# The last two tiles of a feed-forward stage: h turned by TensorE instead of by transfers, the last tile scaled by two engines

## The chip, the cores and the metric

The kernel runs on one core of a Trainium2 chip. The metric is the device time of one execution in microseconds, the median of several runs. A core has TensorE (PE, matmuls; PEld is its weight load), VectorE (DVE), ScalarE (ACT), GpSimd (POOL) and SyncE (SP, which here issues transfers). Each engine takes its own instructions in program order, and they meet only in semaphores.

## What is computed

A block of a transformer over 8 batches of 256 rows of 256 numbers: cross attention with 16 heads and a residual, then a feed-forward part with quantised activations and ternary weights, and a residual. Cut to what matters here:

```python
def act_quant(x):
    scale = 127.0 / jnp.clip(jnp.max(jnp.abs(x), axis=-1, keepdims=True), EPS, None)
    q = jnp.clip(jnp.round(x * scale), -128.0, 127.0) / scale
    return x + jax.lax.stop_gradient(q - x)
def bitlinear(x, w):
    return act_quant(x) @ weight_quant(w).T
...
g = bitlinear(x, w_gate)
u = bitlinear(x, w_up)
h = jnp.square(jax.nn.relu(g)) * u
return bitlinear(h, w_down)
...
x = x + _L0_xattn_ref(_layernorm(x, axis=-1), ctx_1024, ctx_1024, mask_BxS2_ik0, ...)
x = x + _L0_ffn_ref(_layernorm(x, axis=-1), L0_ffn_w_gate, L0_ffn_w_up, L0_ffn_w_down)
```

h has 1024 columns. The row maximum of |h| sets the scale of a row, the scaled h is rounded to integers (exact in bf16), and these are multiplied by the ternary weights.

## The kernel before

The 2048 rows are 16 tiles of 128 rows. Loading, projections and attention fill the first 200 us; the feed-forward stage follows and overlaps the end of attention. The order of each engine is written out by hand. One tile t passes through these steps in the feed-forward stage:

- TensorE, `inner` (L1007): gate into PSUM banks 0 and 1, up into banks 2 and 3, four matmuls each; `turn_x` (L997) has turned the tile's input before.
- ScalarE, `rectify` (L752) and `square` (L758): relu of the gate, then its square. `xq_out` (L746) copies a turned input out of PSUM.
- VectorE, `hidden` (L1326): h = up times the square. `h_scale` (L1332 to L1338): the maximum of |h| over 1024 columns, and from it the scale and its reciprocal. Between the maximum and the scale stands `result(t - 4)` (L1345), the residual of the tile four before.
- ScalarE, `scale_h` (L765): h times the reciprocal plus a large constant, so that it is rounded, 128x1024.
- GpSimd, `h_integers` (L587): the constant is subtracted, and the integers are written as bf16 into `hq`, which has two slots.
- SP, `load_h_turned` (L427): a transposing transfer within the core turns the eight 128x128 blocks of `hq` into `hq_tr`, which has four slots.
- TensorE, `down` (L1017): eight matmuls of 128x256 into one of the banks 6, 7 and 4, three tiles behind the gate of the tile it works on (`body`), and the last three tiles after the loop.
- VectorE, `result` (L1345): the down product times its factor plus the residual, into one of four output slots; SP, `store` (L421): the store of it.

So a tile's h goes from VectorE through ScalarE, GpSimd and a transfer to TensorE, and the last tile's (tile 15) does so with nothing behind it. What a tile waits for stands in `down`:

```python
pe.wait_ge(hq_tr_loaded[t % HT_SLOTS], 16 * (t // HT_SLOTS + 1))
if t >= len(DOWN_BANKS):
    pe.wait_ge(y_ready, t + 1 - len(DOWN_BANKS))
```

Other lines that the rows name: L724, L655 and L702 are ScalarE's copies and scalings in earlier stages (L724 copies turned weights, bf16, out of PSUM; L655 scales with a pointer scale and a pointer bias); L462 is a GpSimd pass from f32 to bf16 and L1131 a VectorE scaling in the projections; L1210 is a VectorE copy of turned bf16 out of PSUM; L955 turns eight 128x128 bf16 blocks, L835 and L817 turn f32 blocks at the start of the program.

Of the kernel before, what the change touches and what calls it, by code (L numbers as in the profile page):

```python
# [18 lines left out]
BF16 = mybir.dt.bfloat16  # L19
I32 = mybir.dt.int32  # L20
ALU = mybir.AluOpType
ACT = mybir.ActivationFunctionType
AX_X = mybir.AxisListType.X

P = 128
B, S, E = 8, 256, 256
H, D = 16, 16
I = 1024
T = B * S
TILES = T // P  # L30
# [27 lines left out]
ROUND = 12582912.0  # L58
# [2 lines left out]
XQ_SLOTS = 4  # L61
HT_SLOTS, Y_SLOTS = 4, 4
X_BANK, DOWN_BANKS = 5, (6, 7, 4)
TURN_STEPS = (7, 8, 9, 10, 12, 13)
PAIR_OF_ONES = 1.00193786621093750

# [50 lines left out]
def build(nc, x, ctx, mask, Wq, bq, Wk, bk, Wv, bv, Wo, bo, Wg, Wu, Wd, out):  # L117
    with ExitStack() as stack:
# [3 lines left out]
        def sem(name):  # L122
            return stack.enter_context(nc.semaphore(name))
# [10 lines left out]
        def bank(n):  # L134
            return pairs[n // 2][:, (n % 2) * 512:(n % 2 + 1) * 512]
# [4 lines left out]
        identf = sb("identf", [P, P])  # L140
        identb = sb("identb", [P, P], BF16)
# [12 lines left out]
        round_col = sb("round_col", [P, 1])  # L154
# [45 lines left out]
        hs = sb("hs", [P, 3, TILES])  # L200
# [6 lines left out]
        hq = xn_flat[:, 0:1024].bitcast(BF16).rearrange("p (s n) -> p s n", s=2)  # L207
        hq_tr = [at.bitcast(BF16).rearrange("p (a e) -> p a e", a=I // P) for at in (
            xn_flat[:, 1024:1536], xn_flat[:, 1536:2048], split_flat[:, 5120:5632], split_flat[:, 5632:6144])]
# [3 lines left out]
        hid = q_stack[:, :, :, :].rearrange("p a b c -> p (a b c)").bitcast(F32)[:, 0:2 * I].rearrange("p (s n) -> p s n", s=2)  # L213
        h_round = k_stack[:, :, :, :].rearrange("p a b c -> p (a b c)").bitcast(F32)[:, 0:2 * I].rearrange("p (s n) -> p s n", s=2)
# [57 lines left out]
        xq_turned, xq_tr_ready = sem("xq_turned"), sem("xq_tr_ready")  # L272
        gate_done, up_done = sem("gate_done"), sem("up_done")
        relu_read, relu2_ready, hid_ready, h_scale_ready = sem("relu_read"), sem("relu2_ready"), sem("hid_ready"), sem("h_scale_ready")
        hq_tr_loaded = [sem(f"hq_tr_loaded{n}") for n in range(HT_SLOTS)]
        h_rounded, hq_ready = sem("h_rounded"), sem("hq_ready")
        down_done, y_ready = sem("down_done"), sem("y_ready")

        block = stack.enter_context(nc.Block())
# [46 lines left out]
        def _(sp):  # L326
# [18 lines left out]
            parts = {"k": k_parts, "q": q_parts}  # L345
# [62 lines left out]
            with sp.Fori(0, (STEPS_B - 4) // 4) as i:  # L408
                for c in range(4):
                    t = At(4 + c, i, 4)  # L410
# [15 lines left out]
                    sp.wait_ge(down_done, t + 1 - HT_SLOTS)  # L426
                sp.dma_start_transpose(hq_tr[t % HT_SLOTS][:, :, :], hq[:, t % 2, :]).then_inc(hq_tr_loaded[t % HT_SLOTS], 16)  # L427

            for t in range(TILES):
                load_h_turned(t)  # L430
                if t >= 4:
                    store(t - 4)
            for t in range(TILES - 4, TILES):
                store(t)
            for n in range(Y_SLOTS):
                sp.wait_ge(out_stored[n], 16 * (TILES // Y_SLOTS))
# [3 lines left out]
        def _(pool):  # L440
# [142 lines left out]
            def h_integers(t):  # L583
                pool.wait_ge(h_rounded, t + 1)
                if t >= 2:
                    pool.wait_ge(hq_tr_loaded[(t - 2) % HT_SLOTS], 16 * ((t - 2) // HT_SLOTS + 1))
                pool.tensor_scalar(hq[:, t % 2, :], h_round[:, t % 2, :], -ROUND, 1.0, ALU.add, ALU.mult).then_inc(hq_ready, 1)  # L587
                pool.tensor_scalar(out_factor[:, t:t + 1], hs[:, 1, t:t + 1], ln[:, YFACTOR, t:t + 1], 1.0, ALU.mult, ALU.mult).then_inc(factor_ready, 1)

            root(slice(0, EARLY), 1)  # L590
# [17 lines left out]
        def _(act):  # L608
# [117 lines left out]
            def step(s):  # L726
                for u in range(UNITS):
# [5 lines left out]
                    if u == 3 and s + 1 < STEPS_B:  # L733
                        max_out(At(s + 1))
                    if u == 4 and s % 2 == 0 and s in TURN_STEPS:
                        turned_ternary(TURN_STEPS.index(s))
                    if u == 7 and s % 2 == 1 and s in TURN_STEPS:
                        turned_ternary(TURN_STEPS.index(s))
                if s % 2 == 0 and 2 <= s <= STEPS_B - 4:
# [20 lines left out]
            def scale_h(t):  # L760
                s = t.mod(2)
                act.wait_ge(h_scale_ready, t.val(1, 1))
                if t.i is not None or t.c >= 2:
                    act.wait_ge(hq_ready, t.val(1, -1))
                act.activation(h_round[:, s, :], hid[:, s, :], ACT.Identity, bias=round_col[:, 0:1],  # L765
                               scale=hs[:, 2, bass.ds(t.val(), 1)]).then_inc(h_rounded, 1)

            def body(t, more=True):
# [17 lines left out]
            for t in (TILES - 2, TILES - 1):  # L786
                body(At(t), False)
            scale_h(At(TILES - 1))


        @block.tensor
        def _(pe):
# [128 lines left out]
            def turn_attn(b):  # L921
# [7 lines left out]
                if b.c >= 3:  # L929
                    pe.wait_ge(ffn_tr_ready, sum(at <= 2 * b.c + 2 for at in TURN_STEPS))  # L930
                for eh in range(EH):
# [13 lines left out]
            def turn_ternary(n):  # L945

                pe.wait_ge(w_ternary, n // 2 + 1)
                pe.wait_ge(x2_ready, (TURN_STEPS[n] - 1) // 2)
                if n >= 1:
# [50 lines left out]
            def inner(t, which, free, done):  # L1000
# [8 lines left out]
                                        start=(eh == 0), stop=(eh == EH - 1))  # L1009
                ins.then_inc(done, 1)  # L1010

            def down(t):
                pe.wait_ge(hq_tr_loaded[t % HT_SLOTS], 16 * (t // HT_SLOTS + 1))
                if t >= len(DOWN_BANKS):
                    pe.wait_ge(y_ready, t + 1 - len(DOWN_BANKS))
                for a in range(I // P):
                    ins = pe.matmul(bank(DOWN_BANKS[t % 3])[:, 0:E], hq_tr[t % HT_SLOTS][:, a, :], wd_tr[:, a, :],  # L1017
                                    start=(a == 0), stop=(a == I // P - 1))
                ins.then_inc(down_done, 1)
# [10 lines left out]
            for n in range(CHUNKS):  # L1030
# [5 lines left out]
                for t in range(CT):  # L1036
                    for eh in range(EH):
                        ins = pe.matmul(v_pair(n)[:, t * E:(t + 1) * E], c_tr[:, n, eh, t * P:(t + 1) * P], w_tr[:, W_V, eh, :],  # L1038
                                        start=(eh == 0), stop=(eh == EH - 1))
# [21 lines left out]
            pe.wait_ge(x2_ready, B)  # L1061
            for t in range(3, TILES):
                body(t)
            for t in range(TILES - 3, TILES):
                down(t)


        @block.vector
        def _(dve):
# [258 lines left out]
            def h_scale(t):  # L1328

                s = t.mod(2)  # L1330
                dve.wait_ge(hid_ready, t.val(1, 1))
                steps.did(dve.tensor_reduce(hs[:, 0, t.c:t.c + 1], hid[:, s, :], AX_X, ALU.max, apply_absolute_value=True))  # L1332
                if t.c >= 4:
                    result(t.c - 4)
                steps.settle()
                steps.did(dve.tensor_scalar(hs[:, 1, t.c:t.c + 1], hs[:, 0, t.c:t.c + 1], 1.0 / 127.0, ln[:, HFLOOR, t.c:t.c + 1], ALU.mult, ALU.max))
                steps.settle()
                dve.reciprocal(hs[:, 2, t.c:t.c + 1], hs[:, 1, t.c:t.c + 1]).then_inc(h_scale_ready, 1)  # L1338

            def result(t):  # L1340
                dve.wait_ge(down_done, t + 1)
                dve.wait_ge(factor_ready, t + 1)
                if t >= Y_SLOTS:
                    dve.wait_ge(out_stored[t % Y_SLOTS], 16 * (t // Y_SLOTS))
                dve.scalar_tensor_tensor(y_out[t % Y_SLOTS], bank(DOWN_BANKS[t % 3])[:, 0:E], out_factor[:, t:t + 1],  # L1345
                                         x_all[:, t, :], ALU.mult, ALU.add).then_inc(y_ready, 1)
# [18 lines left out]
            h_scales(slice(EARLY, TILES))  # L1365
            for t in range(8, TILES):
                body(t)
            for t in range(TILES - 4, TILES):
                result(t)


# [19 lines left out]
```

## Time and profile before

| | |
|---|---|
| median of 3 runs | 269.12 us (268.97 to 270.81) |
| time of the profiled execution | 271.15 us |
| its span, first to last instruction | 269.4 us |
| mean granted TensorE clock over the span | 0.968 |
| busy: TensorE, VectorE, ScalarE, GpSimd | 237.8, 208.1, 177.2, 122.0 us |

The span is one execution taken by the hardware profiler. A row of the timeline is a start, a duration, an engine, a line of the kernel and what it did; several instructions of a kind are merged into one row with their count, and brackets tell how long the engine idled before and what ended that. The tiles are named by their memory, so `hq` appears as xn, `hq_tr` as xn or split, h as q_stack and the rounded h as k_stack. The granted clock is 1.00 at the full level (2.4 GHz) and 0.50 at the lower one (1.2 GHz).

### The profile page before, as it was taken

What the parts mean: (1) busy time and instruction counts of PE and PEld (TensorE: products, weight loads), DVE (VectorE), ACT (ScalarE), POOL (GpSimd) and SP (SyncE); (2) the same over time, 40 slices, a digit from 0 to 9 for tenths busy, and PEclk for the clock granted to TensorE, in tenths of its full rate; (3) what the DMA queues carried; (4) which work ended last, traced back from release to release, by engine and by line L of the source; (5) the groups of instructions that cost most, each with busy time, mean ns of one, the idle gap of its engine ahead of it and who ended that gap; (6) DMA issues with size and microseconds to landing.
All of it is one profiled execution on the core that took longest, in us unless ns stands there. A gap on an engine that the chain in (4) does not pass through costs nothing.

```text
span 269.4 us, 5450 instructions
## 1 busy us (share of the span) xinstructions
PE 237.8 (88%) x1780; PEld 145.7 (54%) x1780; DVE 208.1 (77%) x408; ACT 177.2 (66%) x293; POOL 122.0 (45%) x209
## 2 busy tenths in 40 slices
PE   7899899899699999999999999988895983998832
PEld 6555456676355756566666665654552541454421
DVE  0599987879687697887879778696568898889961
ACT  2485846002599877576876957777558997599940
POOL 9311354530201265475864322235815799467330
PEclk9999999999999999999999999999999899599995
DMA  6894868899724433333332334000001624246444
GB/s 225 271 311 147 267 167 234 250 320 298 271 64 117 121 97 93 94 99 101 103 110 75 108 88 120 1 4 2 2 0 39 61 61 117 73 104 120 117 117 136
DMA packets 61722, 34.37 MB, mean 128 GB/s; under 512 B 20848, under 2 KB 61440, under 8 KB 61696
## 3 DMA queue, kind: packets, MB, share of 16 engines
q1 hardware_dynamic: 59808, 32.73, 43.6%
q10 hardware_dynamic: 1888, 1.32, 1.5%
q8 instruction: 14, 0.23, 0.4%
q14 instruction: 12, 0.10, 0.1%
HBM read 21.31 MB, written 8.39 MB: 110 GB/s over the span
## 4 chain that ended last, share of the span: by engine, by line
PE 54%; DVE 13%; ACT 11%; POOL 8%; issue 8%; DMA 4%; POOLq 0%; SPq 0%; ACTq 0%
PE banks L891 9%; PE banks L904 9%; PE banks L868 8%; PE banks L829 5%; PE banks L941 5%; PE banks L1007 4%; PE banks L1038 4%; ACT k_stack L765 3%; ACT split L702 3%; POOL split L462 3%; DVE neg_max L1182 2%; PE banks L917 2%; POOL xn L587 2%; DVE rest L1140 2%; DVE q_stack L1326 2%
## 5 line engine op out<-in xcount | busy, mean ns | idle before, releaser
L702 ACT ACTIVATE split<-banks 128x512 f32<-128x512 f32 x128 | 72.5, 594 | 42.2 <-PE banks L891 41.7
L1182 DVE TENSOR_REDUCE neg_max<-banks 128x2 f32<-128x512 f32 x128 | 84.2, 685 | 18.6 <-PE banks L868 17.7
L891 PE MATMUL banks<-q_stack,k_stack 99*128 99x256 bf16 x256 | 49.1, 275 | 4.2 <-DMA q_stack<-max_parts 2.0
L868 PE MATMUL banks<-k_stack,q_stack 97*128 97x256 bf16 x256 | 49.1, 272 | 2.1 <-DVE neg_max L1182 1.5
L1007 PE MATMUL banks<-c_tr,c_in 128*128 128x512 bf16 x128 | 36.5, 413 | 9.7 <-DVE q_stack L1326 8.0
L904 PE MATMUL banks<-split,xn 128*32 128x256 f32 x512 | 34.3, 385 | 0.7 <-ACT split L702 0.7
L891 PEld LDWEIGHTS banks<-q_stack,k_stack 99*128 99x128 bf16 x256 | 19.8, 98 | 24.7 <-ACT split L702 13.9
L868 PEld LDWEIGHTS banks<-k_stack,q_stack 97*128 97x128 bf16 x256 | 24.1, 98 | 9.4 <-DVE neg_max L1182 3.7
L587 POOL TENSOR_SCALAR xn<-k_stack 128x1024 bf16<-128x1024 f32 x16 | 16.7, 1046 | 24.3 <-ACT k_stack L765 24.3
L481 POOL TENSOR_SCALAR neg_parts<-neg_max 128x16 bf16<-128x16 f32 x16 | 3.3, 205 | 49.2 <-DVE neg_max L1182 49.2
L1007 PEld LDWEIGHTS banks<-c_tr,c_in 128*128 128x128 bf16 x128 | 11.4, 104 | 24.0 <-DVE q_stack L1326 9.4
L462 POOL TENSOR_SCALAR split<-rest 128x512 bf16<-128x512 f32 x16 | 12.1, 761 | 26.5 <-DVE rest L1140 26.3
L1326 DVE TENSOR_TENSOR q_stack<-banks,xn_tr 128x1024 f32<-128x1024 f32 x16 | 19.5, 1221 | 5.0 <-ACT xn_tr L758 4.1
L765 ACT ACTIVATE k_stack<-q_stack,round_col,hs 128x1024 f32<-128x1024 f32 x16 | 19.7, 1231 | 2.0 <-DVE hs L1338 1.9
L904 PEld LDWEIGHTS banks<-split,xn 128*32 128x32 f32 x512 | 13.4, 109 | 13.0 <-issue 5.9
L1332 DVE TENSOR_REDUCE hs<-q_stack 128x1 f32<-128x1024 f32 x16 | 19.5, 1220 | 0.6
L758 ACT ACTIVATE xn_tr<-c_tr 128x1024 f32<-128x1024 f32 x16 | 16.9, 1057 | 0.5
L1038 PE MATMUL banks<-w_tr,c_tr 128*128 128x256 f32 x64 | 16.5, 380 | 0.0
L752 ACT ACTIVATE c_tr<-banks 128x1024 f32<-128x1024 f32 x16 | 16.2, 1014 | 0.3 <-PE banks L1007 0.2
L829 PE MATMUL banks<-c_tr,w_tr 128*128 128x512 f32 x32 | 14.5, 597 | 1.9 <-DVE rest L1140 1.0
L941 PE MATMUL banks<-w_tr,c_in 128*128 128x256 f32 x64 | 15.2, 380 | 0.0
L829 PE MATMUL banks<-xn_tr,w_tr 128*128 128x512 f32 x32 | 14.5, 596 | 0.0
(136 smaller groups left out, 393.3 us busy)
## 6 DMA issues: line engine op xcount, KB each, us to landing
k_parts<-split SPq DMA_DIRECT2D x8, 384.0 KB, 3.4
k_stack<-k_parts SPq DMA_DIRECT2D x16, 192.0 KB
k_stack<-k_parts SPq DMA_DIRECT2D x48, 64.0 KB
q_parts<-split SPq DMA_DIRECT2D x8, 384.0 KB, 4.1
q_stack<-q_parts SPq DMA_DIRECT2D x16, 192.0 KB
q_stack<-q_parts SPq DMA_DIRECT2D x48, 64.0 KB
out_x<-c_in SPq DMA_DIRECT2D x16, 128.0 KB, 2.0
c_in<-in_ctx SPq DMA_DIRECT2D x3, 512.0 KB, 7.4
```

What stands on the lines that cost most here:

```text
L587: pool.tensor_scalar(hq[:, t % 2, :], h_round[:, t % 2, :], -ROUND, 1.0, ALU.add, ALU.mult).then_inc(hq_ready, 1)
L702: act.activation(probs[:, u, :], bank(2 + u % 2), ACT.Exp, scale=SCALE).then_inc(exp_done, 1)
L765: act.activation(h_round[:, s, :], hid[:, s, :], ACT.Identity, bias=round_col[:, 0:1], scale=hs[:, 2, bass.ds(t.val(), 1)]).then_inc(h_rou ...
L829: ins = pe.matmul(bank(4 + 2 * (j % 2) + oh), w_tr[:, w, eh, oh * P:(oh + 1) * P], src[:, eh, :], start=(eh == 0), stop=(eh == EH - 1))
L868: ins = pe.matmul(bank(max_bank(s, u))[:, k * S:(k + 1) * S], q_stack[0:K_MAX, slot, h, qt * P:(qt + 1) * P], k_stack[0:K_MAX, slot, h, :] ...
L891: ins = pe.matmul(bank(2 + u % 2)[:, k * S:(k + 1) * S], k_stack[0:K_EXP, slot, h, kt * P:(kt + 1) * P], q_stack[0:K_EXP, slot, h, :], sta ...
L904: ins = pe.matmul(bank(4)[32 * h4:32 * h4 + 32, hg * S:(hg + 1) * S], v_aug[:, vslot, kt, half * HH + hg * 4 + h4, :], probs[:, 4 * hg + 2 ...
L941: ins = pe.matmul(bank(7)[:, qt * E:(qt + 1) * E], attn_tr[:, eh, qt * P:(qt + 1) * P], w_tr[:, W_O, eh, :], start=(eh == 0), stop=(eh == ...
L1007: ins = pe.matmul(bank(2 * which + n), xq_tr[:, t.mod(2), eh, :], wgu_tr[:, eh, which * I + n * 512:which * I + (n + 1) * 512], start=(eh ...
L1038: ins = pe.matmul(v_pair(n)[:, t * E:(t + 1) * E], c_tr[:, n, eh, t * P:(t + 1) * P], w_tr[:, W_V, eh, :], start=(eh == 0), stop=(eh == EH ...
L1182: dve.tensor_reduce(neg_max[:, s.mod(2), u // 4, 2 * (u % 4):2 * (u % 4) + 2], bank(max_bank(s, u)).rearrange("p (k n) -> p k n", k=2), AX ...
L1326: dve.tensor_tensor(hid[:, s, :], pairs[1][:, :], relu2[:, s, :], ALU.mult).then_inc(hid_ready, 1)
```

## The change

It touches tiles 14 and 15 (`TAIL` is 14).

- SP issues no transposing transfer for tiles 14 and 15; after tile 13's it only issues stores.
- TensorE turns these tiles' `hq` with matmuls against the identity, eight blocks each, into PSUM: tile 14 into bank 0, tile 15 into bank 1 (low blocks 0 to 3) and into bank 5 (high blocks 4 to 7). `down` of these tiles waits for copies instead of transfers.
- ScalarE copies tile 14's eight blocks and tile 15's low four out of PSUM into `hq_tr`; VectorE copies tile 15's high four.
- Tile 15's scaling and rounding is halved: ScalarE and GpSimd do columns 0 to 511, VectorE does columns 512 to 1023 in two passes.
- In tile 15's `h_scale` the residual of tile 11 moves from between the maximum and the scale to behind the reciprocal; VectorE's order of the rest is written out anew.
- TensorE runs six turns of an f32 identity, whose result nobody reads, between tile 12's and tile 13's `down`.

```diff
+TAIL = TILES - 2
+TAIL_TURNS = 6
...
 (SP)
-            for t in range(TILES):
+            for t in range(TAIL):
                 load_h_turned(t)
                 if t >= 4:
                     store(t - 4)
-            for t in range(TILES - 4, TILES):
+            for t in range(TAIL - 4, TILES):
                 store(t)
...
 (GpSimd, h_integers)
-                pool.tensor_scalar(hq[:, t % 2, :], h_round[:, t % 2, :], -ROUND, 1.0, ALU.add, ALU.mult).then_inc(hq_ready, 1)
+                own = slice(0, I // 2 if t == TILES - 1 else I)
+                pool.tensor_scalar(hq[:, t % 2, own], h_round[:, t % 2, own], -ROUND, 1.0, ALU.add, ALU.mult).then_inc(hq_ready, 1)
...
 (ScalarE, scale_h)
-                act.activation(h_round[:, s, :], hid[:, s, :], ACT.Identity, bias=round_col[:, 0:1],
+                own = slice(0, I // 2 if t.c == TILES - 1 else I)
+                act.activation(h_round[:, s, own], hid[:, s, own], ACT.Identity, bias=round_col[:, 0:1],
...
 (ScalarE, at the end)
             scale_h(At(TILES - 1))
+            act.wait_ge(last_turned, 1)
+            act.wait_ge(down_done, TAIL + 1 - HT_SLOTS)
+            act.activation(hq_tr[TAIL % HT_SLOTS].rearrange("p a e -> p (a e)"), bank(0).bitcast(BF16), ACT.Identity).then_inc(last_copied, 1)
+            act.wait_ge(last_turned, 2)
+            act.wait_ge(down_done, TILES - HT_SLOTS)
+            act.activation(hq_tr[(TILES - 1) % HT_SLOTS][:, 0:4, :].rearrange("p a e -> p (a e)"), bank(1).bitcast(BF16)[:, 0:I // 2],
+                           ACT.Identity).then_inc(last_copied, 1)
...
 (TensorE)
+            def turn_h(t, parts, to, done):
+                for a in parts:
+                    ins = pe.transpose(bank(to).bitcast(BF16)[:, a * P:(a + 1) * P], hq[:, t % 2, a * P:(a + 1) * P], identb[:, :])
+                ins.then_inc(done, 1)
+
+            def run_idle(count):
+                for _ in range(count):
+                    pe.transpose(bank(0)[:, 0:P], identf[:, :], identf[:, :])
+
             def down(t):
-                pe.wait_ge(hq_tr_loaded[t % HT_SLOTS], 16 * (t // HT_SLOTS + 1))
+                if t < TAIL:
+                    pe.wait_ge(hq_tr_loaded[t % HT_SLOTS], 16 * (t // HT_SLOTS + 1))
+                else:
+                    pe.wait_ge(last_copied, t - TAIL + 1)
+                if t == TILES - 1:
+                    pe.wait_ge(high_copied, 1)
...
-            for t in range(TILES - 3, TILES):
-                down(t)
+            pe.wait_ge(relu_read, TILES)
+            run_idle(TAIL_TURNS)
+            down(TAIL - 1)
+            pe.wait_ge(hq_ready, TAIL + 1)
+            turn_h(TAIL, range(8), 0, last_turned)
+            pe.wait_ge(high_ready, 1)
+            pe.wait_ge(xq_tr_ready, TILES)
+            turn_h(TILES - 1, range(4, 8), X_BANK, high_turned)
+            pe.wait_ge(hq_ready, TILES)
+            turn_h(TILES - 1, range(4), 1, last_turned)
+            down(TAIL)
+            down(TILES - 1)
...
 (VectorE, h_scale)
-                if t.c >= 4:
+                if 4 <= t.c < TILES - 1:
                     result(t.c - 4)
...
 (VectorE, at the end)
-            for t in range(TILES - 4, TILES):
+            last, high = (TILES - 1) % 2, slice(I // 2, I)
+            result(TILES - 5)
+            dve.wait_ge(h_scale_ready, TILES)
+            dve.wait_ge(hq_ready, TILES - 2)
+            dve.tensor_scalar(h_round[:, last, high], hid[:, last, high], hs[:, 2, TILES - 1:TILES], ROUND, ALU.mult, ALU.add).then_inc(high_rounded, 1)
+            dve.wait_ge(high_rounded, 1)
+            dve.wait_ge(hq_tr_loaded[(TILES - 3) % HT_SLOTS], 16 * ((TILES - 3) // HT_SLOTS + 1))
+            dve.tensor_scalar(hq[:, last, high], h_round[:, last, high], ROUND, None, ALU.subtract).then_inc(high_ready, 1)
+            result(TILES - 4)
+            dve.wait_ge(high_turned, 1)
+            dve.wait_ge(down_done, TILES - HT_SLOTS)
+            dve.tensor_copy(hq_tr[(TILES - 1) % HT_SLOTS][:, 4:8, :].rearrange("p a e -> p (a e)"),
+                            bank(X_BANK).bitcast(BF16)[:, I // 2:I]).then_inc(high_copied, 1)
+            for t in range(TILES - 3, TILES):
                 result(t)
```

TensorE at the end of the program, before: the up product of tile 15 (L1007), then `down` of tiles 12 to 15 (L1017), each behind its transfer.

```order
L1007 MATMUL banks<-c_tr,c_in 128x512 [waits hid_ready]
L1007 MATMUL banks<-c_tr,c_in 128x512 x3
L1017 MATMUL banks<-c_tr,xn 128x256 [waits y_ready,hq_tr_loaded0]
L1017 MATMUL banks<-c_tr,xn 128x256 x7
L1017 MATMUL banks<-c_tr,xn 128x256 [waits y_ready,hq_tr_loaded1]
L1017 MATMUL banks<-c_tr,xn 128x256 x7
L1017 MATMUL banks<-c_tr,split 128x256 [waits y_ready,hq_tr_loaded2]
L1017 MATMUL banks<-c_tr,split 128x256 x7
L1017 MATMUL banks<-c_tr,split 128x256 [waits y_ready,hq_tr_loaded3]
L1017 MATMUL banks<-c_tr,split 128x256 x7
```

TensorE in the same place after the change, from tile 12's `down` on (now L1045; L1033 are the idle turns, L1028 the turns of h).

```order
L1045 MATMUL banks<-c_tr,xn 128x256 [waits y_ready,hq_tr_loaded0]
L1045 MATMUL banks<-c_tr,xn 128x256 x7
L1033 MATMUL banks<-identf 128x128 [waits relu_read]
L1033 MATMUL banks<-identf 128x128 x5
L1045 MATMUL banks<-c_tr,xn 128x256 [waits y_ready,hq_tr_loaded1]
...
L1028 MATMUL banks<-identb,xn 128x128 [waits hq_ready]
L1028 MATMUL banks<-identb,xn 128x128 x7
L1028 MATMUL banks<-identb,xn 128x128 [waits xq_tr_ready,high_ready]
...
L1028 MATMUL banks<-identb,xn 128x128 [waits hq_ready]
...
L1045 MATMUL banks<-c_tr,split 128x256 [waits y_ready,last_copied]
L1045 MATMUL banks<-c_tr,split 128x256 x7
L1045 MATMUL banks<-c_tr,split 128x256 [waits y_ready,high_copied,last_copied]
```

The turns of both tiles stand behind tile 13's `down`, and tile 14's `down` stands behind all turns of tile 15.

VectorE at the end of the program, before: the maximum of tile 15 (L1332), the residual of tile 11 (L1345), the scale and its reciprocal (L1336, L1338), and the residuals of tiles 12 to 15.

```order
L1332 TENSOR_REDUCE hs<-q_stack 128x1 [waits hid_ready]
L1345 SCALAR_TENSOR_TENSOR c_in<-banks,out_factor,x_all 128x256 [waits out_stored3,factor_ready,down_done]
L1336 TENSOR_SCALAR hs<-hs,ln 128x1 [waits dve_steps]
L1338 RECIPROCAL hs<-hs 128x1 [waits dve_steps]
L1345 SCALAR_TENSOR_TENSOR c_in<-banks,out_factor,x_all 128x256 [waits out_stored0,factor_ready,down_done]
```

VectorE there after the change (L1370 the maximum, L1374 and L1376 the scale and its reciprocal, L1383 a residual, L1410 and L1413 the two passes over the high half, L1417 the copy).

```order
L1370 TENSOR_REDUCE hs<-q_stack 128x1 [waits hid_ready]
L1374 TENSOR_SCALAR hs<-hs,ln 128x1 [waits dve_steps]
L1376 RECIPROCAL hs<-hs 128x1 [waits dve_steps]
L1383 SCALAR_TENSOR_TENSOR c_in<-banks,out_factor,x_all 128x256 [waits out_stored3,factor_ready,down_done]
L1410 TENSOR_SCALAR k_stack<-q_stack,hs 128x512 [waits hq_ready,h_scale_ready]
L1413 TENSOR_SCALAR xn<-k_stack 128x512 [waits hq_tr_loaded1,high_rounded]
L1383 SCALAR_TENSOR_TENSOR c_in<-banks,out_factor,x_all 128x256 [waits out_stored0,factor_ready,down_done]
L1417 COPY split<-banks 128x512 [waits down_done,high_turned]
```

The residual of tile 11 now follows the reciprocal, and two passes and a copy stand among the residuals.

## Rows read from the trace of the kernel before

**Rows 1.** The page's first line.

```profile
span 269.4 us, 5450 instructions
```

**Rows 2.** Chain of waits, 252 to 270 us: start, length, what.

```profile
261.99 2.73 DMA split<-xn
...
264.76 1.90 PE banks L1017 x8
```

**Rows 3.** Timeline, 252 to 270 us: start, length, engine, line, operation, idle before.

```profile
255.39 1.04 PE L1017 MATMUL banks<-c_tr,xn 128*128 128x256 bf16 x8
...
257.62 1.22 DVE L1332 TENSOR_REDUCE hs<-q_stack 128x1 f32<-128x1024 f32 x1
...
258.24 1.05 PE L1017 MATMUL banks<-c_tr,xn 128*128 128x256 bf16 x8 [1.82 <-DMA xn<-xn]
...
259.39 0.16 DVE L1338 RECIPROCAL hs<-hs 128x1 f32<-128x1 f32 x1
259.50 0.88 DVE L1345 SCALAR_TENSOR_TENSOR c_in<-banks,out_factor,x_all 128x256 f32<-128x256 f32 x2
259.59 1.24 ACT L765 ACTIVATE k_stack<-q_stack,round_col,hs 128x1024 f32<-128x1024 f32 x1 [1.89 <-DVE hs L1338]
...
260.91 1.05 POOL L587 TENSOR_SCALAR xn<-k_stack 128x1024 bf16<-128x1024 f32 x1 [1.84 <-ACT k_stack L765]
...
261.63 1.10 PE L1017 MATMUL banks<-c_tr,split 128*128 128x256 bf16 x8 [2.34 <-DMA split<-xn]
...
266.69 0.48 DVE L1345 SCALAR_TENSOR_TENSOR c_in<-banks,out_factor,x_all 128x256 f32<-128x256 f32 x1 [3.44 <-PE banks L1017]
```

**Rows 4.** Stretches: length, then PE, PEld, DVE, ACT, POOL busy, clock, DMA share, GB/s.

```profile
2.00:4.00 2.00, 2.00 (x10) 1.95 (x10) 0.00 (x0) 0.00 (x0) 2.00 (x1) 1.00 0.80 265
...
262.00:262.50 0.50, 0.50 (x7) 0.36 (x4) 0.00 (x0) 0.00 (x0) 0.21 (x1) 0.99 0.00 0
262.50:263.00 0.50, 0.23 (x2) 0.00 (x0) 0.23 (x1) 0.00 (x0) 0.00 (x0) 0.50 0.00 0
```

**Rows 5.** Timeline, 197 to 225 us: a tile with no residual behind its maximum.

```profile
207.74 1.22 DVE L1332 TENSOR_REDUCE hs<-q_stack 128x1 f32<-128x1024 f32 x1
...
209.24 0.16 DVE L1338 RECIPROCAL hs<-hs 128x1 f32<-128x1 f32 x1
```

**Rows 6.** Groups by line and shape, ScalarE: busy us, mean ns of one, idle before.

```profile
L765 ACT ACTIVATE k_stack<-q_stack,round_col,hs 128x1024 f32<-128x1024 f32 x16 | 19.7, 1231 | 2.0 <-DVE hs L1338 1.9
...
L724 ACT ACTIVATE c_tr<-banks 128x1024 bf16<-128x1024 bf16 x6 | 6.0, 1007 | 0.0
...
L746 ACT ACTIVATE c_in<-banks 128x256 bf16<-128x256 bf16 x14 | 5.2, 372 | 6.2 <-PE banks L997 6.1
...
L655 ACT ACTIVATE xn<-x_all,ln 128x256 f32<-128x256 f32 x8 | 4.3, 591 | 1.3 <-DVE ln L1124 1.3
```

**Rows 7.** Lines L462, L1131, L1210: shortest/median/longest ns, first and last start us.

```profile
L462 POOL TENSOR_SCALAR split<-rest x16: 620/622/1169, 16.8 to 46.5; 128x512 bf16<-128x512 f32 x16
...
L1131 DVE TENSOR_SCALAR xn<-x_all,ln x8: 400/407/710, 14.6 to 32.6; 128x256 f32<-128x256 f32 x8
...
L1210 DVE COPY c_in<-banks x2: 280/285/290, 189.1 to 197.1; 128x256 bf16<-128x256 bf16 x2
```

**Rows 8.** Timeline, PE alone: turns at four places of the program.

```profile
1.95 2.40 PE L835 MATMUL banks<-identf 128*128 128x128 f32 x10 [1.95 <-POOL identb L449]
...
6.55 1.04 PE L817 MATMUL banks<-identf,c_in 128*128 128x128 f32 x8
...
148.51 0.62 PE L955 MATMUL banks<-identb,wgu_q 128*128 128x128 bf16 x8
...
230.99 0.42 PE L997 MATMUL banks<-identb,c_in 128*128 128x128 bf16 x2
```

**Rows 9.** L427, the transposing transfers: from issue to landing, all sixteen.

```profile
DMA to landing us min/median/max: 2.7/2.7/4.7
```

More of the change, by code:

```diff
@@ L276, in build @@
         h_rounded, hq_ready = sem("h_rounded"), sem("hq_ready")
+        high_rounded, high_ready = sem("high_rounded"), sem("high_ready")
+        last_turned, high_turned = sem("last_turned"), sem("high_turned")
+        last_copied, high_copied = sem("last_copied"), sem("high_copied")
         down_done, y_ready = sem("down_done"), sem("y_ready")
```

## The prediction

> **What bounds the kernel now.** I read first the page's span, then the chain of waits, then the timeline of the last 14 us, then the granted clock there. The profiled execution spans 269.4 us [rows 1] and took 271.15 us with what lies around the span; the median of the runs is 269.12 us. The sum below is a difference inside the span, so I take it from the median unchanged.
>
> All that the change touches lies behind 255 us. The reader is to see in the chain [rows 2] that the end belongs to one tile, the last one (tile 15): its transfer that turns h takes 2.73 us, then eight matmuls of the down projection take 1.90 us. The timeline [rows 3] gives the whole of it: VectorE takes the maximum of |h| from 257.62, the reciprocal starts at 259.39, ScalarE scales from 259.59 (1.24 us), GpSimd makes integers from 260.91 (1.05 us), the transfer is issued at 261.99, the matmuls run from 264.76 to 266.66 and VectorE's last result starts at 266.69. After that come only the store and the end, 2.7 us which the change leaves alone. TensorE meanwhile waits: after tile 12's matmuls (255.39 + 1.04) it runs tile 13's at 258.24 and tile 14's at 261.63, each just after a transfer, and idles in between. Its granted clock is 0.99 until 262.5 and 0.50 from there [rows 4], the lower of the two levels (1.2 GHz); so tile 15's eight matmuls take 1.90 us where tile 13's took 1.05 at 2.4 GHz.
>
> **The change, part by part.** I follow tile 15 from 257.62; nothing ahead of that moves on any engine but SP.
>
> *result(11) behind the reciprocal.* Today the residual of tile 11 stands between the maximum and the scale. Where it does not stand there, the reciprocal starts 1.50 us after the maximum's start (207.74 to 209.24, [rows 5]); here it is 1.77. So the reciprocal starts at 259.12 and ScalarE, 0.20 later as now, at 259.32. Gain 0.27.
>
> *Half on ScalarE and GpSimd.* ScalarE's same form on 1024 elements takes 1231 ns, the line with two pointer operands on 256 elements 591 ns [rows 6]: 0.833 ns for an element, so 512 take about 0.80 us, to 260.12. GpSimd follows 0.08 later, at 260.20; its row of exactly this shape (128x512, f32 to bf16) has a median of 622 ns and a longest of 1169 [rows 7]. I take 0.62: low half ready at 260.82. Gain so far 261.96 - 260.82, or 1.14.
>
> *The other half on VectorE.* Its residual of tile 11 runs first (0.44 us, half of the 0.88 for two at 259.50, [rows 3]), from 259.23 to 259.67. Then two passes over 128x512 for which the trace has no row. The nearest, a scaling with two pointers of 128x256, takes 400 ns at best [rows 7]: one pass is at least that and at most twice that. I take 0.55 each, nearer to the bottom since the fixed part is paid once: with 0.05 for the wait between them, the high half is ready at 260.82 too. Bounds 260.5 and 261.35. Behind these passes on VectorE stand the residuals of tiles 12 to 15; of these only 15's is late for anything.
>
> *Turns and copies for transfers.* Two transfers and two issues on SP go. Tile 14: TensorE turns it right behind tile 13's matmuls, from 259.25; eight bf16 turns take 0.62 us [rows 8], to 259.9. ScalarE is busy until 260.12, then copies 128x1024 bf16 out of PSUM in 1.01 us [rows 6], to 261.15. That is earlier than the transfer (261.6) and no longer what ends last. Tile 15: TensorE starts its two times four turns at 260.87, to 261.49. ScalarE's copy of 512 lies between 372 ns for 256 and 1007 for 1024, 0.58 on the line through them, from 261.54 to 262.12. VectorE's copy of the other four blocks costs more than the 285 ns of 256 elements and less than 0.57; it starts at about 261.3, behind the residual of tile 12, and is done by 261.9, so it is covered by ScalarE's. In TensorE's order tile 14's matmuls come in between: eight with a step of 0.11 us, from 261.35, so tile 15's can start at 262.24 at the earliest, about where the copies end. At the full clock they end 1.05 later, at 263.29, against 266.66: 3.37 less.
>
> Split up, that is 0.27 from the order on VectorE, 0.87 from the halves, 0.85 from the clock (1.90 to 1.05), and the rest, 1.38, from the transfer: 2.80 us between GpSimd's end and the matmuls becomes 1.42. Against it I set 0.2 for the two halves disturbing each other (below). **Sum: 3.15 us less.**
>
> *Idle turns.* Six f32 turns stand between tile 12's and tile 13's matmuls, where TensorE idles from 256.43 to 258.24. Ten at the start of the program took 2.40 us [rows 8], so six take at most 1.44 and fit; cost nothing. If that cover went, at most 1.44 would stand before tile 13, and 14's turns would be late by as much. The wait ahead of them, for the reading of the last gate product, is over by then.
>
> *Stores.* SP no longer holds tiles 10 and 11's stores behind transfers. They go out earlier, next to tile 13's transfer, and this can delay its landing: between 0 and the 2.0 us by which the longest landing exceeds the median [rows 9]. I take 0, as one store already runs beside each transfer now.
>
> *The two halves at once.* GpSimd's and VectorE's passes overlap from 260.2 to 260.8. Where GpSimd's 128x512 form and VectorE's 128x256 scaling ran in the same stretch, the longest of the first is 1169 ns and of the second 710, against 622 and 407 in the median [rows 7]. So they do disturb each other, by 0.3 to 0.55 us when the whole is overlapped; here part is, and I take 0.2. The Trainium skill speaks against the split here: its GPSIMD Engine Reference, section 8 (Key points), says that GpSimd shares its SBUF interfaces with VectorE and contends with VectorE instructions that use two ports or read two SBUF inputs. The longest rows fit that; by the rule alone the halves would run one after the other and the time would be 266.3.
>
> **The rivals.** (1) *The clock falls before the last matmuls.* For it: it fell at 262.5 after TensorE had idled 2.3 us [rows 3, 4], and much of its new work is turns. If it falls at the same moment, tile 15's matmuls end at about 264.1: 2.5 less, 266.6. If it falls before tile 15's turns, these take about 1.1 (two at the lower level took 0.42, [rows 8]), tile 14's matmuls 1.7 and tile 15's 1.9: to 265.5, 1.2 less, 267.9. Against it: from 258.24 TensorE now has work for most of the time. And at the start, when it had done nothing but turns, ten of them took 2.40 us and later eight of the same shape took 1.04 [rows 8]: by these durations turns alone raised it, although the granted clock's own row already reads 1.00 there [rows 4]. The Trainium skill says otherwise (TensorE: Matmul & The Clock Gate, Part 4: PE-mode transpose): a transpose does not count as busy in the same way, and the full clock does not engage on it. By that the idle turns do nothing and the fall at 262.5 stays, 266.6. The rows at the start do not agree, so I give this rival 0.22.
>
> (2) *The split halves hold each other up in full*: VectorE's passes at 0.8 us each or GpSimd's at 1.17. The turns of tile 15 then start near 261.4 and the matmuls end at 263.85: 2.8 less, 266.3. Chance 0.15.
>
> (3) *Slower: tile 13 holds up all turns.* TensorE takes its work strictly in order, and both tiles' turns now stand behind tile 13's matmuls, which wait for the last transfer, now beside two stores. If that lands after 4.7 us instead of 2.7 [rows 9], tile 13's matmuls start at 260.2, after an idle stretch long enough for the lower clock: 1.9 to 262.1, 1.1 of turns to 263.2, the copy to 264.25 while tile 15 is turned, 1.7 and 1.9 of matmuls to 267.85. That is 1.2 later than now, 270.3. It decides from a landing of about 3.5 us on. Against it: the median of sixteen is 2.7. Chance 0.03.
>
> **How the numbers follow.** Forecast 269.12 - 3.15 = 266.0, chance 0.60; the rivals have 0.22, 0.15 and 0.03. With VectorE's passes at the bottom and no disturbance the matmuls end at 263.05, 265.5; two of the runs of before lie 0.15 apart, so the low end is 265.3. The high end takes in rival 2 and the near half of rival 1: 267.1. One per cent, about what a measurement of this kernel can tell from no change, is 2.7 us, or 266.4. Faster by over 1%: nearly all of the forecast and two thirds of rival 2, 0.66. Slower by over 1%: only a landing later than any row, 0.02. Within 1%: 0.32.
>
> **What would show it.** After: no transfer behind 256 us; ScalarE's 128x512 scaling near 0.80 us and 0.27 us earlier; eight turns of tile 14 right behind tile 13's matmuls; tile 15's matmuls starting near 262.2 and taking 1.05 at a granted clock of 1.00. It is wrong if the clock is 0.50 in that stretch, if the turns of tile 15 start later than 261.4, or if tile 13's matmuls start later than 258.5.

## The result and the profile after

The change takes 266.18 us in the median (265.12 to 266.83, 4 runs) against 269.92 for the kernel before in its runs of both sessions. The ratio is 0.9878 with a 95% interval of 0.9839 to 0.9916, or 3.3 us less. Run once more beside the experiments it gave 0.9863 (0.9828 to 0.9899). All ratios are of executions in the fast state; one of the six of that second run (269.72 us) and one of the ten of *passes first* (269.40 us) were in the slower one and are left out.

The profiled spans differ by more, 269.4 and 264.6 us. Part of that is no effect of the change: tile 15's maximum of |h|, ahead of which the instructions are the same but for six idle turns and one earlier store, starts at 257.62 in the one execution [rows 3] and at 256.20 in the other, and between 254.70 and 256.77 in all that follow here. So below I measure from that start: *the tail* runs from it to the end of the span. It is 269.4 - 257.62, or 11.78 us before, and 264.6 - 256.20, or 8.40 after: 3.38 less. Each tail is that of one execution.

The timeline of the kernel after, from tile 15's maximum on (start, length, engine, line, operation, idle before and what ended it):

```profile
254.84 0.82 PE L1033 MATMUL banks<-identf 128*128 128x128 f32 x6
...
256.20 1.22 DVE L1370 TENSOR_REDUCE hs<-q_stack 128x1 f32<-128x1024 f32 x1
...
256.83 1.05 PE L1045 MATMUL banks<-c_tr,xn 128*128 128x256 bf16 x8 [1.18 <-DMA xn<-xn]
...
257.70 0.17 DVE L1376 RECIPROCAL hs<-hs 128x1 f32<-128x1 f32 x1
...
257.72 0.61 PE L1028 MATMUL banks<-identb,xn 128*128 128x128 bf16 x8
257.81 0.48 DVE L1383 SCALAR_TENSOR_TENSOR c_in<-banks,out_factor,x_all 128x256 f32<-128x256 f32 x1
257.90 0.81 ACT L772 ACTIVATE k_stack<-q_stack,round_col,hs 128x512 f32<-128x512 f32 x1 [1.63 <-DVE hs L1376]
258.21 0.48 DVE L1410 TENSOR_SCALAR k_stack<-q_stack,hs 128x512 f32<-128x512 f32 x1
258.62 1.00 ACT L798 ACTIVATE split<-banks 128x1024 bf16<-128x1024 bf16 x1
258.73 0.43 DVE L1413 TENSOR_SCALAR xn<-k_stack 128x512 bf16<-128x512 f32 x1
258.80 0.83 POOL L593 TENSOR_SCALAR xn<-k_stack 128x512 bf16<-128x512 f32 x1 [1.16 <-ACT k_stack L772]
...
259.21 0.87 PE L1028 MATMUL banks<-identb,xn 128*128 128x128 bf16 x8 [0.89 <-DVE xn L1413]
...
259.65 0.43 DVE L1417 COPY split<-banks 128x512 bf16<-128x512 bf16 x1
...
259.92 1.91 PE L1045 MATMUL banks<-c_tr,split 128*128 128x256 bf16 x16
...
260.12 0.60 ACT L801 ACTIVATE split<-banks 128x512 bf16<-128x512 bf16 x1 [0.49 <-PE banks L1028]
...
261.87 0.48 DVE L1383 SCALAR_TENSOR_TENSOR c_in<-banks,out_factor,x_all 128x256 f32<-128x256 f32 x1 [0.39 <-PE banks L1045]
```

The reader is to see where tile 15's path runs now. The reciprocal starts 1.50 us after the maximum (1.77 before), ScalarE's half takes 0.81, GpSimd's 0.83, and the sixteen matmuls of tiles 14 and 15 run without a gap from 259.92. Between GpSimd's end (259.63) and tile 15's matmuls lay 2.80 us; now it is 1.15. The sixteen matmuls end at 261.83 and the last eight need 1.05 of that, so tile 15's start at 260.78. The turns' merged row (259.21, eight) holds the high four behind VectorE and the low four behind GpSimd.

The stretches of the kernel after (columns as in [rows 4]) show the clock that the last matmuls had:

```profile
261.00:262.00 1.00, 0.83 (x8) 0.49 (x6) 0.61 (x2) 0.00 (x0) 0.00 (x0) 1.00 0.38 131
262.00:263.00 1.00, 0.00 (x0) 0.00 (x0) 0.35 (x1) 0.00 (x0) 0.00 (x0) 1.00 0.38 131
```

It stays at 1.00 (2.4 GHz) to the last matmul, where before it fell to 0.50 at 262.5 [rows 4].

### The profile page after: what moved, and what is told of

Same layout as the page of the kernel before. It is cut to its first block, busy times and chain, and to the rows that moved or that the text cites. A ratio compares the mean times of both kernels' runs of the same rounds, so it can differ in the third digit from the quotient of the medians.

```text
span 264.6 us, 5501 instructions
## 1 busy us (share of the span) xinstructions
PE 237.6 (90%) x1802; PEld 146.5 (55%) x1802; DVE 209.5 (79%) x411; ACT 177.9 (67%) x295; POOL 121.4 (46%) x209
## 4 chain that ended last, share of the span: by engine, by line
PE 44%; DVE 16%; ACT 11%; POOL 9%; issue 8%; SPq 4%; DMA 4%; ACTq 1%; POOLq 0%
PE banks L918 9%; PE banks L905 9%; PE banks L882 7%; PE banks L1066 4%; PE banks L955 4%; PE banks L1021 4%; ACT k_stack L772 4%; DVE rest L1178 3%; DMA bq_col<-in_L_xattn_bq 3%; SPq L364 3%; POOL split L467 3%; DVE split L1185 3%; POOL xn L593 3%; ACT split L708 2%; PE banks L931 2%
## 5 line engine op out<-in xcount | busy, mean ns | idle before, releaser
L593 POOL TENSOR_SCALAR xn<-k_stack 128x1024 bf16<-128x1024 f32 (+1 forms) x16 | 16.5, 1030 | 23.7 <-ACT k_stack L772 23.7
L772 ACT ACTIVATE k_stack<-q_stack,round_col,hs 128x1024 f32<-128x1024 f32 (+1 forms) x16 | 19.3, 1204 | 1.8 <-DVE hs L1376 1.6
L1370 DVE TENSOR_REDUCE hs<-q_stack 128x1 f32<-128x1024 f32 x16 | 19.5, 1220 | 0.6
```

Of the source, the lines that this page charges most:

```text
L593: pool.tensor_scalar(hq[:, t % 2, own], h_round[:, t % 2, own], -ROUND, 1.0, ALU.add, ALU.mult).then_inc(hq_ready, 1)
L772: act.activation(h_round[:, s, own], hid[:, s, own], ACT.Identity, bias=round_col[:, 0:1], scale=hs[:, 2, bass.ds(t.val(), 1)]).then_inc(h ...
```

## The experiments

All are edits of the kernel after, except the fill of turns, which is one of the kernel before. Their results:

| run | start of the maximum | span | tail | ratio of times (95%) |
|---|---|---|---|---|
| kernel before | 257.62 | 269.4 | 11.78 | 1 |
| the change | 256.20 | 264.6 | 8.40 | 0.9878 (0.9839 to 0.9916) |
| the change again | 255.06 | 263.4 | 8.34 | 0.9863 (0.9828 to 0.9899) |
| no idle turns | 255.18 | 263.5 | 8.32 | 0.9865 (0.9822 to 0.9908) |
| residual put back | 256.77 | 265.2 | 8.43 | 0.9890 (0.9847 to 0.9933) |
| passes first | 255.03 | 263.2 | 8.17 | 0.9888 (0.9849 to 0.9927) |
| GpSimd held back | 254.70 | 263.4 | 8.70 | one execution, 265.19 us |
| no halves | 256.00 | 266.9 | 10.90 | 0.9919 (0.9888 to 0.9950) |
| no halves, filled | 255.07 | 264.3 | 9.23 | 0.9894 (0.9837 to 0.9950) |
| transfers put back | 255.30 | 266.2 | 10.90 | 0.9983 (0.9956 to 1.0010) |
| before, filled | 255.25 | 266.1 | 10.85 | 0.9975 (0.9949 to 1.0001) |
| five blocks and three | 255.66 | 263.8 | 8.14 | 0.9855 (0.9818 to 0.9893) |

By the times alone only *transfers put back* and *before, filled* stand apart from the change; the intervals of all others overlap with its own. What the other experiments say, they say by the tail and the rows of one execution each.

**The change again.** 

> The change once more, beside the others. My theory: the saving is fixed, 3.4 us of tail, whatever the rest of the run does: tail 8.3 to 8.5 and a ratio near 0.988. Rival: part of it hangs on where in the run the clock falls, and the tail moves by 0.5 us or more from execution to execution.

8.34 us of tail, the same path. Between these two executions the saving doesn't move, although the maximum starts 1.14 us apart.

**No idle turns.**

```diff
-TAIL_TURNS = 6
+TAIL_TURNS = 0
```

> The change without its six idle turns. 'Tail' is the time from the start of tile 15's maximum of |h| on VectorE to the end of the span: 11.78 us before, 8.40 with the change. My theory: TensorE has nothing to do between tile 12's and tile 13's matmuls, so the idle turns cost nothing, and without them the turns of h and the matmuls alone keep the granted clock at 1.00 to the last matmul: tail 8.3 to 8.5, the sixteen matmuls at the end in 1.9 us. Rival: it is the idle turns that hold the clock; then it reads 0.50 within the last matmuls, these take 2.4 to 3.5 us and the tail is 8.9 to 9.9.

The tail is 8.32 us, and the last matmuls, as the timeline of this run shows, keep their time:

```profile
256.73 0.61 PE L1028 MATMUL banks<-identb,xn 128*128 128x128 bf16 x8
...
258.90 1.91 PE L1045 MATMUL banks<-c_tr,split 128*128 128x256 bf16 x16
```

So the idle turns cost nothing and, in this execution, brought nothing: the turns of h and the matmuls alone hold the clock.

**Before, filled.**

```diff
+            pe.wait_ge(relu_read, TILES)
+            for t, count in ((TILES - 3, 8), (TILES - 2, 14), (TILES - 1, 14)):
+                for _ in range(count):
+                    pe.transpose(bank(0)[:, 0:P], identf[:, :], identf[:, :])
-            for t in range(TILES - 3, TILES):
                 down(t)
```

> The kernel before with nothing but idle f32 turns added: 8, 14 and 14 of them ahead of the matmuls of tiles 13, 14 and 15, while TensorE waits for the transfers. It tells what turns do to the clock. My theory (turns count as work): the granted clock stays 1.00 to the last matmul, tile 15's eight matmuls take 1.05 instead of 1.90 us, tail 10.8 to 11.0 us instead of 11.78. Rival, the page's rule that a transpose does not count as busy: the clock falls to 0.50 ahead of tile 15's matmuls as before, these take 1.9 us, tail 11.7 to 11.9.

The timeline and one stretch of this run:

```profile
260.11 1.69 PE L1067 MATMUL banks<-identf 128*128 128x128 f32 x14
...
262.37 1.05 PE L1017 MATMUL banks<-c_tr,split 128*128 128x256 bf16 x8 [0.58 <-DMA split<-xn]
```

```profile
262.00:263.00 1.00, 0.63 (x6) 0.57 (x7) 0.00 (x0) 0.00 (x0) 0.00 (x0) 1.00 0.78 264
```

Nothing differs from before but the turns, and tile 15's matmuls take 1.05 us at a granted clock of 1.00 instead of 1.90 at 0.50. Turns held the clock here. The Trainium skill's sentence that a transpose does not count as busy in the same way and does not engage the full clock (TensorE: Matmul & The Clock Gate, Part 4: PE-mode transpose) does not agree with that: here the measurement decides. By itself the fill is worth 0.93 us of tail, and 0.9975 in time, too little to be told from no change with certainty.

**Transfers put back.**

```diff
-            for t in range(TAIL):
+            for t in range(TILES):
+                if t == TILES - 1:
+                    sp.wait_ge(high_ready, 1)
                 load_h_turned(t)
...
-            act.wait_ge(last_turned, 1)
...
-            turn_h(TAIL, range(8), 0, last_turned)
...
```

> The change with the transfers of tiles 14 and 15 put back in place of turns and copies; the two halves, VectorE's order and the six idle turns stay. My theory: tile 15's integers are there 3.45 us after the maximum's start, the transfer takes 2.75 from there, and the matmuls follow at the lower clock, since TensorE idles around tile 14's matmuls again: 1.9 us, and 2.75 to the end: tail 10.7 to 11.0 us. Rival: six idle turns hold the clock through this stretch: granted clock 1.00, last eight matmuls in 1.05 us, tail 9.9 to 10.2. Second rival: the transfers were hidden in the main, the gain came from halves and order: tail below 9.2.

Tail 10.90 us; the timeline of this run:

```profile
257.90 0.83 POOL L595 TENSOR_SCALAR xn<-k_stack 128x512 bf16<-128x512 f32 x1 [1.16 <-ACT k_stack L774]
...
259.29 1.89 PE L1035 MATMUL banks<-c_tr,split 128*128 128x256 bf16 x8 [2.31 <-DMA split<-xn]
...
261.56 1.89 PE L1035 MATMUL banks<-c_tr,split 128*128 128x256 bf16 x8 [0.38 <-DMA split<-xn]
```

```profile
260.00:261.00 1.00, 1.00 (x6) 0.51 (x4) 0.00 (x0) 0.00 (x0) 0.00 (x0) 0.50 1.15 259
```

Both sets of matmuls run at the lower clock (0.50), six idle turns ahead of tile 13 notwithstanding. From GpSimd's end (258.73) to tile 15's matmuls it takes 2.83 us, against 1.15 after the change. Turning on TensorE is thus worth about 1.68 us for the way and 0.84 for the clock; the tails differ by 2.50. Without it the other parts are worth 0.88 of tail, and 0.9983 in time, which can't be told from no change.

**No halves.** ScalarE and GpSimd take all of tile 15.

```diff
-                own = slice(0, I // 2 if t == TILES - 1 else I)
+                own = slice(0, I)
...
-            dve.tensor_scalar(h_round[:, last, high], ...
-            dve.tensor_scalar(hq[:, last, high], ...
...
-            pe.wait_ge(high_ready, 1)
+            pe.wait_ge(hq_ready, TILES)
```

> The change with tile 15 scaled by ScalarE and rounded by GpSimd whole; the turns, the copies and the order of VectorE's residuals stay. My theory: ScalarE takes 1.23 instead of 0.81 us, GpSimd 1.05 instead of 0.83, and all eight turns follow instead of four (0.23 more): tail 9.2 to 9.35 us. Rival: the matmuls of tile 14 can use the time, and ScalarE's copy of tile 14 was the bound in any case: tail below 8.8.

Neither: 10.90 us. The timeline and the stretches of this run say why:

```profile
259.02 1.05 POOL L593 TENSOR_SCALAR xn<-k_stack 128x1024 bf16<-128x1024 f32 x1 [1.58 <-ACT k_stack L772]
...
260.12 0.95 PE L1028 MATMUL banks<-identb,xn 128*128 128x128 bf16 x8 [2.01 <-POOL xn L593]
...
260.86 3.29 PE L1045 MATMUL banks<-c_tr,split 128*128 128x256 bf16 x16
```

```profile
259.00:260.00 1.00, 0.00 (x0) 0.00 (x0) 0.00 (x0) 0.84 (x1) 0.98 (x1) 1.00 0.73 254
260.00:261.00 1.00, 0.88 (x9) 0.89 (x10) 0.32 (x1) 0.00 (x0) 0.31 (x2) 0.62 0.00 0
261.00:262.00 1.00, 1.00 (x7) 0.69 (x6) 0.49 (x2) 0.60 (x1) 0.00 (x0) 0.50 0.00 0
```

TensorE idles 2.01 us until GpSimd is done, and then the clock falls: the sixteen matmuls take 3.29 us instead of 1.91. I had left the clock out of this expectation. The profiled execution (268.68 us) is the longest of this kernel's ten, the shortest took 265.94; by the ratios, 0.9919 against 0.9878, the halves are worth about 1.1 us (the intervals overlap) and not 2.5. How many of the ten had the lower clock at the end was not seen.

**No halves, filled.** The same with 14 idle turns in that gap, into bank 2, which nobody reads any more.

```diff
+            pe.wait_ge(hid_ready, TILES)
+            for _ in range(14):
+                pe.transpose(bank(2)[:, 0:P], identf[:, :], identf[:, :])
             pe.wait_ge(hq_ready, TILES)
```

> The change without the halves, as in the run before of that kind (tail 10.90 us, granted clock 0.50 in the last matmuls), with 14 idle f32 turns into banks 2 and 3 added between tile 14's turns and tile 15's, where TensorE waits. It tells how much of the 2.5 us that the halves are worth is the clock. My theory: the clock holds at 1.00, sixteen matmuls take 1.9 instead of 3.29 us and the tail is 9.2 to 9.4. Rival: the passes themselves cost 2.5 us and the tail stays above 10.5.

Tail 9.23 us; the timeline of this run:

```profile
257.02 1.70 PE L1099 MATMUL banks<-identf 128*128 128x128 f32 x14
...
259.19 0.62 PE L1028 MATMUL banks<-identb,xn 128*128 128x128 bf16 x8 [0.47 <-POOL xn L593]
...
259.65 1.91 PE L1045 MATMUL banks<-c_tr,split 128*128 128x256 bf16 x16
```

```profile
260.00:261.00 1.00, 1.00 (x12) 0.82 (x10) 0.72 (x3) 0.45 (x1) 0.00 (x0) 1.00 0.00 0
```

At equal clock the halves are worth 9.23 - 8.37 (the mean of the change's two), or 0.86 us of tail. The other 1.67 of the profiled execution before it was the clock.

**Residual put back** between tile 15's maximum and its scale.

```diff
-                if 4 <= t.c < TILES - 1:
+                if t.c >= 4:
                     result(t.c - 4)
...
-            result(TILES - 5)
```

> The change with the residual of tile 11 put back between tile 15's maximum and its scale. My theory: ScalarE's, GpSimd's and VectorE's passes over tile 15 start 0.27 us later, and so do the turns and the matmuls, since nothing else is late there: tail 8.65 to 8.75 us instead of 8.40. Rival: TensorE's order (tile 14's matmuls first) sets the start of tile 15's matmuls and hides it: tail below 8.5.

The theory missed: 8.43 us, the same as the change. The timeline of this run:

```profile
258.53 0.16 DVE L1376 RECIPROCAL hs<-hs 128x1 f32<-128x1 f32 x1
258.73 0.49 DVE L1409 TENSOR_SCALAR k_stack<-q_stack,hs 128x512 f32<-128x512 f32 x1
258.73 0.81 ACT L772 ACTIVATE k_stack<-q_stack,round_col,hs 128x512 f32<-128x512 f32 x1 [1.90 <-DVE hs L1376]
259.25 0.43 DVE L1412 TENSOR_SCALAR xn<-k_stack 128x512 bf16<-128x512 f32 x1
...
259.63 0.62 POOL L593 TENSOR_SCALAR xn<-k_stack 128x512 bf16<-128x512 f32 x1 [1.42 <-ACT k_stack L772]
```

The scale is later (ScalarE starts 1.96 us after the maximum instead of 1.70), but VectorE's passes now follow the reciprocal at once. The second ends at 259.68, just as GpSimd begins, and GpSimd takes 0.62 us instead of 0.83. So the low half is ready 3.48 us after the maximum instead of 3.43. It is the rival's number, but not the rival's cause: TensorE's order hides nothing here, as the matmuls start 0.29 us behind GpSimd's end in both kernels.

**GpSimd held back** until VectorE's passes are done.

```diff
+                if t == TILES - 1:
+                    pool.wait_ge(high_ready, 1)
```

> The change with GpSimd's half pass over tile 15 held back until VectorE's two passes are done. My theory (the two engines hold each other up): GpSimd's pass takes 0.62 us instead of 0.83, VectorE's passes stay at 0.45 to 0.5, and as GpSimd starts 0.4 later the low half is ready 0.15 to 0.25 later: tail 8.55 to 8.7. Rival: 0.83 is what the pass costs on this data at any time: it takes 0.83 again and the tail is 8.8.

The tail is 8.70 us; the timeline of this run:

```profile
257.22 0.43 DVE L1415 TENSOR_SCALAR xn<-k_stack 128x512 bf16<-128x512 f32 x1
257.57 0.48 DVE L1385 SCALAR_TENSOR_TENSOR c_in<-banks,out_factor,x_all 128x256 f32<-128x256 f32 x1
...
257.83 0.62 POOL L595 TENSOR_SCALAR xn<-k_stack 128x512 bf16<-128x512 f32 x1 [1.69 <-DVE xn L1415]
```

GpSimd takes 0.62 us, although VectorE's residual of tile 12 (257.57) still runs beside it; it is the second pass that slows it. VectorE's passes take 0.48 and 0.43 with and without the wait. So the cost of the overlap falls on GpSimd alone: 0.21 us for an overlap of 0.36 (258.80 to 259.16 in the change). The Trainium skill says that GpSimd shares its SBUF interfaces with VectorE and contends with VectorE instructions in a two-port mode or with two SBUF inputs (GPSIMD Engine Reference, section 8, Key points). The trace agrees that the two contend, by these 0.21 us; which mode VectorE's pass ran in no run here shows.

**Passes first.** The residual of tile 11 goes behind both the reciprocal and the passes.

```diff
-            result(TILES - 5)
             dve.wait_ge(h_scale_ready, TILES)
...
+            result(TILES - 5)
             result(TILES - 4)
```

> The change with one edit: on VectorE the residual of tile 11 stands behind the two passes over tile 15's high half instead of ahead of them (both still behind the reciprocal). My theory after the run with the residual between maximum and scale: the residual's own place is worth 0.27 us, but where it pushes VectorE's passes onto GpSimd's it costs 0.21 there. So here, with the residual out of the way of both, GpSimd's half takes 0.62 instead of 0.83 us and the tail (start of tile 15's maximum to the end of the span) is 8.1 to 8.25 us, 0.2 less than with the change (8.34 and 8.40). Rival: the place of the residual has no effect, TensorE's order sets the end, tail 8.35 to 8.45.

Tail 8.17 us, as foreseen; the timeline of this run:

```profile
257.25 0.43 DVE L1412 TENSOR_SCALAR xn<-k_stack 128x512 bf16<-128x512 f32 x1
...
257.59 0.87 DVE L1383 SCALAR_TENSOR_TENSOR c_in<-banks,out_factor,x_all 128x256 f32<-128x256 f32 x2
257.62 0.62 POOL L593 TENSOR_SCALAR xn<-k_stack 128x512 bf16<-128x512 f32 x1 [1.15 <-ACT k_stack L772]
```

With both out of the way the early scale keeps its gain: 8.17 against 8.43 with the residual between maximum and scale, 0.26. The two residuals (257.59) run beside GpSimd's pass and don't slow it.

**Five blocks and three.** Five of tile 15's blocks to VectorE, three to ScalarE and GpSimd, and the residuals behind the passes.

```diff
+LOW = 3
...
-                own = slice(0, I // 2 if t == TILES - 1 else I)
+                own = slice(0, LOW * P if t == TILES - 1 else I)
...
-            turn_h(TILES - 1, range(4, 8), X_BANK, high_turned)
+            turn_h(TILES - 1, range(LOW, 8), X_BANK, high_turned)
```

> The change with five of tile 15's eight blocks on VectorE and three on ScalarE and GpSimd, and with the residuals of tiles 11 and 12 behind VectorE's passes and its copy. My theory: what ends last in the change is GpSimd's half (ready 3.43 us after the maximum's start), so a shorter half there and an earlier start on VectorE bring tile 14's matmuls forward until ScalarE's copy of tile 14 sets them, 0.3 us: tail 8.0 to 8.2. Rival: ScalarE's copy of tile 14 or VectorE's longer copy is late next: tail 8.3 or more. The time itself should not be told from the change's.

8.14 us, the shortest tail, with the lowest ratio, 0.9855, which lies within the interval of the change: the time doesn't tell these versions apart. The tail is as foreseen, but the split into five and three did not bring it: this run also moves the residuals, and *passes first*, with four and four, has 8.17. GpSimd's three blocks take 0.66 us, more than the 0.62 of four blocks there, with VectorE's longer second pass beside them again, and tile 15's matmuls then wait 0.2 us for ScalarE's copy.

## Why the prediction came out, and where it did not

- *The path.* Tile 15 alone set the end, and the forecast of 3.15 us less (its terms add up to 3.17) stands against 3.38 of tail and 3.3 in time. Step by step from the maximum's start, the change saves 0.27 to the reciprocal, another 0.64 to GpSimd's end (4.34 became 3.43 in all), 1.65 from there to tile 15's matmuls and 0.85 in them. These terms stand near the forecast ones and don't hide each other's errors; the one that was off is the way. Tile 13's matmuls started as early as ever (0.63 us after the maximum's start, 0.62 before), although tiles 9's and 10's stores ran beside its transfer. Of the rivals only the disturbance of the halves was seen, at the 0.2 that the sum already had.
- *The transfer and the clock.* Foreseen 1.38 and 0.85, measured about 1.65 to 1.68 and 0.84 to 0.85. The first was sized too small because it had all eight turns of tile 15 behind both halves, which were to be ready together, 3.20 us after the maximum's start. In fact VectorE's passes take 0.48 and 0.43 us and not 0.55 each, so the high half is ready at 2.96, and GpSimd's at 3.43: the high half is turned by then, and only four turns follow.
- *The halves.* Foreseen 0.87 up to GpSimd's end, less 0.2 for disturbance. Measured there is 0.64, or 0.85 less the 0.21 that GpSimd loses. The 0.86 at equal clock is the sum of this 0.64 and of the four turns that no longer stand behind GpSimd (the matmuls start 0.29 us behind its end instead of 0.52), so its nearness to 0.87 is chance. What the prediction missed is that the halves also keep TensorE's wait short. Without them it idles 2 us, and in the profiled execution the clock fell: the rival of the clock is real, it lay one edit away.
- *The order on VectorE.* Foreseen 0.27 as the worth of this part. This is the step that failed. The reciprocal does start 0.27 earlier, but the residual moves into the way of VectorE's passes and these onto GpSimd's, which costs 0.21. With the order undone the tail is 8.43 against 8.37, no difference that can be told. The 0.2 for the two halves disturbing each other had the right size, but it fell on GpSimd alone, and that this price hung on the same edit was not seen.
- *The idle turns.* At no cost, as foreseen, and also of no use that was seen: turns held the clock in the two filled kernels, but the change kept it without these six. The prediction took the turns at the program's start as a sign that turns raise the clock; they are none, as the granted clock already reads 1.00 beside them [rows 4]. The two filled kernels are the evidence. Whether another execution, in which the clock falls at another moment, needs the six was not tried.

## What to carry to other kernels

In a tail where one tile passes from engine to engine, sum its path and look at the granted clock of the last stretch: idle TensorE cost twice here, once as waiting and once as slower matmuls behind it. A transfer that only rearranges data can go to an engine that waits for it anyway, and the work so gained held the clock here too. Before an instruction is moved out of one path, look at what it is moved in front of.

## What the runs showed that I had not expected

- A GpSimd pass of 128x512 takes 0.62 us beside VectorE's residuals and 0.83 where 0.36 us of it lie beside VectorE's second pass, while VectorE's times don't change.
- Idle f32 turns in the gaps keep the granted clock at 1.00 where it falls to 0.50 without them: once in the kernel before (11.78 to 10.85 us of tail), once in the change without halves (10.90 to 9.23). In the twelve profiled executions it fell ahead of the end of the last matmuls in three, those with a wait of 2.0 to 2.3 us on TensorE around the fall (before, transfers put back, no halves), and read 1.00 to the last matmul in the other nine.
- The twelve executions, whose instructions up to there are the same but for a few idle turns and a store, reach tile 15's maximum up to 2.9 us apart (254.70 to 257.62), so a profile's span alone would have shown 4.8 us where 3.4 are the change's.
